# Exponentials, u and normalized x kept in PSUM in a conditioned linear-attention kernel

## The chip, the cores and the metric

The kernel runs on one core of one Trainium2 chip. The metric is device time in microseconds (us); lower is better. Before the change it is 1826.43 us, the median of three runs (1825.11 to 1827.5).

The core's engines each run their own list of instructions in order and meet through semaphores: PE (TensorE, matmuls), DVE (VectorE), ACT (ScalarE), POOL (GpSimd), and SP (SyncE), which here only issues DMAs. SBUF is the working memory, 128 partitions wide; PSUM is the accumulator memory, eight banks of 128 partitions x 512 f32, which PE writes and DVE and ACT can read and write.

## The reference

The batch has 128 elements, each with 128 tokens of 512 features in 16 heads of 32. `cond` has one row of 512 per element and serves both as embedding and as output gate.

```python
xn = layer_norm(x, norm_g, norm_b)
q = softmax(xn @ Wq + bq  by head, over its 32 features)
k = softmax(xn @ Wk + bk  by feature, over the 128 tokens)
v = xn @ Wv + bv
ctx = einsum('bnhd,bnhl->bhdl', k, v)
y = einsum('bnhd,bhdl->bnhl', q, ctx)
scale, shift = split(silu(cond) @ emb_W + emb_b)
h = layer_norm(y, sn_g, sn_b) * (1 + scale) + shift
out = x + cond * (silu(h) @ out_W + out_b)
```

## The kernel before, in words

Each matmul works on f16 pairs: a value is held as a high part and a low part (the rest), and three products (high by high, high by low, low by high) are summed in PSUM, by the helper `three` (L293). So each f32 tensor that enters a matmul is copied to f16 by ACT (`x16`, `q16`, `k16`, `v_hi`, `c_hi`, `s_hi`) and its rest is formed by DVE (x, q, k) or POOL (v, c, s). x, q and k are then turned by DMA transposes (`xT`, `qT`, `kT`).

One batch element b goes through these steps. Normalize x: statistics `xst`, `xmv`, `xve` (DVE), `xrs` = power -1/2 (POOL), `xhat` (DVE, L723), split and transpose. Project: `ps_v` and `ps_q` (tokens on partitions, 12 matmuls of 512 columns each), `ps_k` (features on partitions, 48 of 128 columns). k: `kmx`, `km`, `knb` (DVE, L708 to L714) make the negative maximum per feature, ACT takes `ek` = exp with its sum `ksum` (L486), then k is split. q: `q32` (DVE, L696), maximum `qmx` (L699), `qd` = difference (POOL, L810), `qe` = exp (ACT, L493), `qsum` and its reciprocal `rq` (DVE), `qn` = product (POOL, L799), then q is split. Context: `ps_c` from k and v, times a block mask scaled by 1/ksum (`maskr`, POOL, L789; `ctx32`, DVE, L686), split. y: `ps_y` from q and the context; statistics `yst`, `ymv`, `yve` (DVE), `yrs` (POOL, L821), `ynm` (DVE, L654), `yhat` (ACT, L503), four PE transposes into `ps_yT` (L360), `u32` and `th` = tanh (ACT), `s32` = (th + 1) u (DVE, L691), split (`s_lo`, POOL, L805). Output: `ps_o`, `o1` (DVE), `o2` and `ot` (POOL, L816 and L827), DMA out.

The profile names some tiles by the memory that they lie over: `w_q` on the left of L691 is `s32`, `w_k` on the left of L789 and L686 is `maskr` and `ctx32`, `w_v` is `u32` or `th`, `embw` on the left is `yhat`, `w_o` and `w_q` at L816 and L827 are `o2` and `ot`, and `x`, `q`, `k` are the f16 pairs.

The order of the work is written out by hand. Every engine runs `one(n)` for slots n = -10 to 137; in it stands a list of steps, each for an element n plus or minus an offset, so one slot holds work on some ten elements. `each(n - 2)` is the element two slots behind. Semaphore waits stand ahead of each step, and one for the buffer that it overwrites. PSUM has one bank for each of `ps_k`, `ps_c`, `ps_v`, `ps_q`, `ps_y`, `ps_yT`, `ps_o`; a bank is freed for the next element when its reader has finished. Set-up work (weights, tables) runs ahead of slots -3 to 3.

Of the kernel before, what the change touches and what calls it, by code (L numbers as in the profile page):

```python
# [57 lines left out]
def cond_attention(nc, x, cond, norm_g, norm_b, Wq, bq, Wk, bk, Wv, bv, emb_W, emb_b, sn_g, sn_b,  # L58
                   out_W, out_b, out):
    with ExitStack() as ctx:  # L60
# [226 lines left out]
        def _(pe):  # L287
# [62 lines left out]
            def one(n):  # L350
                for b in each(n):
                    token_proj(b, "v", ps_v, v32_rdy, v_ps)
                for b in each(n - 3):
                    pe.wait_ge(yhat_rdy, b + 1)
                    if b >= 1:
                        pe.wait_ge(u_rdy, b)
                    else:
                        pe.wait_ge(gam_rdy, 1)
                    for d in range(KC):
                        mm = pe.transpose(ps_yT[:, d, :], yhat[:, b % 2, d * P:(d + 1) * P], ident[:, :])  # L360
                    mm.then_inc(yT_ps, 1)
                for b in each(n):
                    token_proj(b, "q", ps_q, q32_rdy, q_ps)
                for b in each(n):
# [10 lines left out]
                for b in each(n - 2):  # L375
                    pe.wait_ge(qT_in[b % 2], 16 * (b // 2 + 1))
                    pe.wait_ge(cl_rdy, b + 1)
                    if b >= 1:
                        pe.wait_ge(yhat_rdy, b)
                    for d in range(KC):  # L380
                        mm = three(ps_y[:, d, :], [(qT[:, b % 2, d, :], qT[:, b % 2, KC + d, :], c_hi[:, b % 2, d, :], c_lo[:, b % 2, d, :])])
                    mm.then_inc(y_ps, 1)
                for b in each(n - 1):
                    pe.wait_ge(kT_in[b % 2], 16 * (b // 2 + 1))
                    pe.wait_ge(vl_rdy, b + 1)
                    if b >= 1:
                        pe.wait_ge(ctx_rdy, b)
                    for d in range(KC):
                        f = slice(d * P, (d + 1) * P)
                        mm = three(ps_c[:, d, :], [(kT[:, b % 2, d, :], kT[:, b % 2, KC + d, :], v_hi[:, b % NV, f], v_lo[:, b % NV, f])])  # L390
                    mm.then_inc(ctx_ps, 1)
                for b in each(n - 3):
# [464 lines left out]
```

## Time and profile before

| what | value |
|---|---|
| median of three runs | 1826.43 us |
| the profiled execution's own time | 1828.36 us |
| its span, first to last instruction | 1826.6 us |
| mean granted PE clock | 0.989 of full speed |
| PE busy | 1626.9 us (89%) |
| DVE busy | 1673.1 us (92%) |
| POOL busy | 1421.0 us (78%) |
| ACT busy | 1133.9 us (62%) |

The busy shares are of the whole span, start-up and run-out included. A busy engine is not always a working one: the length of an instruction runs from its start to its end, and takes in time in which it stood still for an operand. Successive matmuls overlap, so their lengths don't add up; their starts do. The steady part repeats one slot per batch element, and what a slot takes is read from the starts of the same instruction in successive slots.

### The profile page before, as it was taken

How to read it: one execution, taken by the hardware profiler on the slowest of the kernel's cores; microseconds unless marked ns; L12 is line 12 of the kernel's file. 1: busy time of each engine (PE TensorE's matmuls, PEld its weight loads, DVE VectorE, ACT ScalarE, POOL GpSimd, SP SyncE). 2: the span in 40 equal slices, each digit the busy share in tenths (PEclk: the TensorE clock that was granted, in tenths of full speed). 3: DMA queues.
4: the chain of work that ended last, by engine and by line, in shares of the span. 5: the costliest groups of instructions: out<-in, count | busy, mean ns of one | idle time of the engine just before them, and what ended most of it. 6: DMA issues, size and time to landing. Idle time of an engine off the chain costs nothing.

```text
span 1826.6 us, 41955 instructions
## 1 busy us (share of the span) xinstructions
PE 1626.9 (89%) x14453; PEld 1036.4 (57%) x14453; DVE 1673.1 (92%) x3001; ACT 1133.9 (62%) x2725; POOL 1421.0 (78%) x1302
## 2 busy tenths in 40 slices
PE   7598998998999999989989989989989989989994
PEld 5365555655655655555555556556556556556562
DVE  6699999999999999999999999999999999999984
ACT  5366666666666666666666666666666666666663
POOL 1578878878878878878888788788788788788786
PEclk9899999999999999999999999999999999999997
DMA  6355756655655656656656656655656756656653
GB/s 214 64 107 125 144 130 131 148 129 131 146 132 131 144 131 135 140 134 128 145 134 134 138 134 135 140 132 145 132 131 141 136 131 144 132 131 145 121 124 115
DMA packets 482762, 244.99 MB, mean 134 GB/s; under 512 B 413916, under 2 KB 413944, under 8 KB 482552
## 3 DMA queue, kind: packets, MB, share of 16 engines
q1 hardware_dynamic: 482496, 242.30, 59.0%
q8 instruction: 116, 1.90, 0.4%
q14 instruction: 94, 0.77, 0.2%
q10 hardware_dynamic: 56, 0.01, 0.0%
HBM read 108.02 MB, written 33.55 MB: 78 GB/s over the span
## 4 chain that ended last, share of the span: by engine, by line
POOL 34%; DVE 30%; issue 29%; ACT 5%; PE 1%; POOLq 1%; DMA 0%; SPq 0%; DVEq 0%; ACTq 0%
POOL w_o L816 9%; DVE ynm L654 8%; POOL c_lo L802 8%; POOL qd L810 7%; POOL yrs L821 6%; DVE v L672 5%; ACT c_hi L523 4%; DVE w_k L686 4%; DVE xst L657 4%; DVE qsum L676 4%; POOL s_lo L805 3%; DVE xmv L659 1%; DVE k L666 1%; DVE rq L680 0%; ACT w_v L512 0%
## 5 line engine op out<-in xcount | busy, mean ns | idle before, releaser
L486 ACT ACTIVATE ek<-ps_k,knb,qk_fac 128x128 f32<-128x128 f32 x512 | 227.6, 453 | 278.7 <-DVE knb L714 278.7
L293 PE MATMUL ps_k<-xT,w_hi_k 128*128 128x128 f16 x4096 | 356.8, 219 | 0.0
L293 PE MATMUL ps_k<-xT,w_lo_k 128*128 128x128 f16 x2048 | 349.6, 219 | 0.0
L293 PEld LDWEIGHTS ps_k<-xT,w_hi_k 128*128 128x128 f16 x4096 | 320.1, 98 | 30.2
L821 POOL TENSOR_TENSOR yrs<-yve,minus_half 128x1 f32<-128x1 f32 x128 | 117.2, 916 | 280.5 <-DVE yve L733 280.5
L293 PE MATMUL ps_v<-w_hi_v,xT 128*128 128x512 f16 x1024 | 325.8, 379 | 3.8 <-DMA xT<-x 3.0
L293 PE MATMUL ps_q<-w_hi_q,xT 128*128 128x512 f16 x1024 | 325.5, 379 | 0.0
L512 ACT ACTIVATE w_v<-ps_yT,tabs 128x128 f32<-128x128 f32 x512 | 192.8, 457 | 98.9 <-PE ps_yT L360 96.7
L503 ACT ACTIVATE embw<-ps_y,ynm,yrs 128x512 f32<-128x512 f32 x128 | 99.5, 777 | 194.2 <-DVE ynm L654 194.2
L360 PE MATMUL ps_yT<-ident,embw 128*128 128x128 f32 x512 | 84.1, 287 | 147.0 <-ACT embw L503 146.9
L293 PE MATMUL ps_o<-w_hi_o,s_hi 128*128 128x512 f16 x512 | 196.0, 383 | 5.2 <-POOL s_lo L805 5.2
L293 PEld LDWEIGHTS ps_k<-xT,w_lo_k 128*128 128x128 f16 x2048 | 200.4, 98 | 0.0
L802 POOL TENSOR_TENSOR c_lo<-w_k,c_hi 128x512 f16<-128x512 f32 x128 | 178.5, 1395 | 27.8 <-ACT c_hi L523 27.8
L654 DVE SCALAR_TENSOR_TENSOR ynm<-ymv,yrs 128x1 f32<-128x1 f32 x128 | 154.2, 1204 | 45.9 <-POOL yrs L821 45.9
L293 PE MATMUL ps_o<-w_lo_o,s_hi 128*128 128x512 f16 x512 | 195.9, 383 | 0.0
L293 PE MATMUL ps_o<-w_hi_o,s_lo 128*128 128x512 f16 x512 | 195.8, 382 | 0.0
L293 PE MATMUL ps_v<-w_lo_v,xT 128*128 128x512 f16 x512 | 194.1, 379 | 0.0
L293 PE MATMUL ps_q<-w_lo_q,xT 128*128 128x512 f16 x512 | 194.0, 379 | 0.0
L789 POOL TENSOR_TENSOR w_k<-mask,rk 128x512 f32<-128x512 f32 x128 | 185.1, 1446 | 7.7 <-issue 7.7
L293 PEld LDWEIGHTS ps_v<-w_hi_v,xT 128*128 128x128 f16 x1024 | 100.3, 98 | 128.8 <-DMA xT<-x 8.1
L360 PEld LDWEIGHTS ps_yT<-ident,embw 128*128 128x128 f32 x512 | 53.9, 141 | 209.5 <-ACT embw L503 209.1
L816 POOL TENSOR_TENSOR w_o<-w_o,embw 128x512 f32<-128x512 f32 x128 | 162.3, 1268 | 0.4 <-DVE w_o L704 0.3
...
## 6 DMA issues: line engine op xcount, KB each, us to landing
xin<-in_x_dram SPq DMA_DIRECT2D x128, 256.0 KB, 3.2
embw<-in_cond_dram SPq DMA_DIRECT2D x128, 256.0 KB, 3.5
xres<-in_x_dram SPq DMA_DIRECT2D x128, 256.0 KB, 3.7
out_dram<-w_q SPq DMA_DIRECT2D x128, 256.0 KB, 3.2
xT<-x SPq DMA_TRANSPOSE x128, 4.3
...
kT<-k SPq DMA_TRANSPOSE x128, 3.1
qT<-q SPq DMA_TRANSPOSE x128, 3.1
```

Of the source, the lines that this page charges most:

```text
L293: mm = pe.matmul(out_ap, lhsT, rhs, start=(at == 0), stop=(at == total - 1))
L360: mm = pe.transpose(ps_yT[:, d, :], yhat[:, b % 2, d * P:(d + 1) * P], ident[:, :])
L486: e = nc.scalar.activation(ek[:, b % NEK, d, :], ps_k[:, d, :], ACT.Exp, bias=knb[:, b % 2, d:d + 1], scale=qk_fac[:, 1:2], accum_out=ksum ...
L503: nc.scalar.activation(yhat[:, b % 2, :], ps_y[:, :, :], ACT.Identity, bias=ynm[:, b % 2, :], scale=yrs[:, b % 2, :]).then_inc(yhat_rdy, 1)
L512: u = nc.scalar.activation(u32[:, b % 2, c, :], ps_yT[:, c, :], ACT.Identity, bias=tabs[:, b, T_B + c:T_B + c + 1], scale=tabs[:, b, T_G + ...
L654: stt(ynm[:, b % 2, :], ymv[:, b % 2, 0:1], -1.0, yrs[:, b % 2, :], ALU.mult, ALU.mult).then_inc(ynm_rdy, 1)
L672: stt(v32[:, b % 2, :], ps_v[:, :, :].rearrange("p c d -> p (c d)"), v_fac[:, 0:1], bias["v"][:, :], ALU.mult, ALU.add).then_inc(v32_rdy, 1)
L789: tt(maskr[:, b % 2, :, :], mask[:, :, :], rk[:, b % 2, :, :].to_broadcast([P, KC, P]), ALU.mult).then_inc(maskr_rdy, 1)
L802: tt(c_lo[:, b % 2, :, :], ctx32[:, b % 2, :, :], c_hi[:, b % 2, :, :], ALU.subtract).then_inc(cl_rdy, 1)
L810: tt(qd[:, b % 2, :, :], q32[:, b % 2, :, :], qmx[:, b % 2, :, :].to_broadcast([P, H, DH]), ALU.subtract).then_inc(qd_rdy, 1)
L816: tt(o2[:, b % 2, :], o1[:, b % 2, :], gate[:, b % 4, :], ALU.mult).then_inc(o2_rdy, 1)
L821: tt(yrs[:, b % 2, :], yve[:, b % 2, :], minus_half[:, :], ALU.pow).then_inc(yrs_rdy, 1)
```

## The change

The diff does the following.

- `ek`, `qe`, `u32` and `xhat` lose their SBUF tiles. ACT writes exp of k back into `ps_k`, exp of q into `ps_q`, u into `ps_yT`; DVE writes normalized x into a new bank `ps_x`, still with a TENSOR_SCALAR. The splits, `qsum`, `th` and `s32` read these banks.
- `kmx` and `km` go to a small PSUM tile `ps_s`. `ynm` becomes a TENSOR_SCALAR with `yrs` as a per-partition scalar.
- q is split without its 1/sum. POOL's `qn` goes; DVE's new `y32` = y times `rq` takes its place behind the y matmul, from PSUM into SBUF, and `yst` and `yhat` read `y32`.
- To free banks, `ps_c` and `ps_y` become one bank `ps_cy`, which context and y use in turn; `ps_k` is now held until k is split, and `ps_q` until q is split and summed, where each was free at exp or at `q32` before.
- The steps of every engine are put in a new order, with other offsets: k and q are projected one slot behind v (k and q at n - 1), their exp, sums and splits move back too, and the steps of one dependent chain on DVE are laid between those of another.

```diff
-        q32, qd, qe, qn = (sb(name, [P, 2, H, DH]) for name in ("q32", "qd", "qe", "qn"))
+        q32, qd, y32 = (sb(name, [P, 2, H, DH]) for name in ("q32", "qd", "y32"))
...
-        ps_c = bank("ps_c")
+        ps_x = bank("ps_x")
+        ps_cy = bank("ps_cy")
+        ps_s = ctx.enter_context(nc.psum_tensor("ps_s", [P, 2, 2, KC], F32))
...
-        ps_y = bank("ps_y")
...  # PE, ahead of the matmuls into ps_k, ps_cy (context) and ps_q
-                        pe.wait_ge(ek_rdy, b)
+                        pe.wait_ge(kl_rdy, b)
...
+                    if made["y"]:
+                        pe.wait_ge(y32_rdy, made["y"])
...
+                for b in each(n - 1):
+                    if b >= 1:
+                        pe.wait_ge(qsum_rdy, b)
+                    token_proj(b, "q", ps_q, ql_rdy, q_ps)
...  # ACT
-                        e = nc.scalar.activation(ek[:, b % NEK, d, :], ps_k[:, d, :], ACT.Exp, bias=knb[:, b % 2, d:d + 1],
+                        e = nc.scalar.activation(ps_k[:, d, :], ps_k[:, d, :], ACT.Exp, bias=knb[:, b % 2, d:d + 1],
...
-                    nc.scalar.activation(x16[:, b % 2, 0, :], xhat[:, b % 2, :], ACT.Copy).then_inc(xh_rdy, 1)
+                    nc.scalar.activation(x16[:, b % 2, 0, :], ps_x[:, :, :], ACT.Copy).then_inc(xh_rdy, 1)
...
-                    nc.scalar.activation(qe[:, b % 2, :, :], qd[:, b % 2, :, :], ACT.Exp).then_inc(qe_rdy, 1)
+                    nc.scalar.activation(ps_q[:, :, :].rearrange("p c (h d) -> p (c h) d", d=DH), qd[:, b % 2, :, :], ACT.Exp).then_inc(qe_rdy, 1)
...  # DVE
-                    stt(ynm[:, b % 2, :], ymv[:, b % 2, 0:1], -1.0, yrs[:, b % 2, :], ALU.mult, ALU.mult).then_inc(ynm_rdy, 1)
+                    ts(ynm[:, b % 2, :], ymv[:, b % 2, 0:1], yrs[:, b % 2, :], -1.0, ALU.mult, ALU.mult).then_inc(ynm_rdy, 1)
...
-                    ts(xhat[:, b % 2, :], xin[:, b % 4, :], xmv[:, b % 2, 0:1], xrs[:, b % 2, :],
+                    ts(ps_x[:, :, :].rearrange("p c d -> p (c d)"), xin[:, b % 4, :], xmv[:, b % 2, 0:1], xrs[:, b % 2, :],
...
-                    stt(s32[:, b % 2, :, :], th[:, b % 2, :, :], 1.0, u32[:, b % 2, :, :], ALU.add, ALU.mult).then_inc(s_rdy, 1)
+                    stt(s32[:, b % 2, :, :], th[:, b % 2, :, :], 1.0, ps_yT[:, :, :], ALU.add, ALU.mult).then_inc(s_rdy, 1)
...
+                    tt(y32[:, b % 2, :, :], ps_cy[:, :, :].rearrange("p c (h d) -> p (c h) d", d=DH),
+                       rq[:, b % NRQ, :, :].to_broadcast([P, H, DH]), ALU.mult).then_inc(y32_rdy, 1)
...
-                    stt(km1[:, b % 2, :], kmx[:, b % 2, :], qk_fac[:, 1:2], bk_col[:, :], ALU.mult, ALU.add).then_inc(km1_rdy, 1)
-                    dve.wait_ge(km1_rdy, b + 1)
+                    stt(ps_s[:, b % 2, 1, :], ps_s[:, b % 2, 0, :], qk_fac[:, 1:2], bk_col[:, :], ALU.mult, ALU.add).then_inc(km1_rdy, 1)
+                for b in each(n - 3):
+                    dve.wait_ge(ymv_rdy, b + 1)
...  # POOL
-                    tt(qn[:, b % 2, :, :], qe[:, b % 2, :, :], rq[:, b % 2, :, :].to_broadcast([P, H, DH]), ALU.mult).then_inc(qn_rdy, 1)
```

How the order moves is shown at three places. First DVE, in the steady part, from the maximum of k to `ynm`. Before, a chain stands together (`kmx`, `km1`, `knb`; `yst`, `ymv`, `yve`):

```order
L708 TENSOR_REDUCE kmx<-ps_k 128x4
L710 SCALAR_TENSOR_TENSOR km1<-kmx,qk_fac,bk_col 128x4
L714 SCALAR_TENSOR_TENSOR knb<-km1,bk_col 128x4
L717 SCALAR_TENSOR_TENSOR q16<-qn,q16 128x512
L723 TENSOR_SCALAR xhat<-xin,xmv,xrs 128x512
L727 BN_STATS yst<-ps_y 128x6
L729 BN_AGGR ymv<-yst 128x2
L733 TENSOR_SCALAR yve<-ymv,y_eps 128x1
L736 TENSOR_TENSOR x16<-xhat,x16 128x512
L649 RECIPROCAL rk<-ksum 128x4
L654 SCALAR_TENSOR_TENSOR ynm<-ymv,yrs 128x1
```

The same place of DVE now, where `ps_s` is the maximum of k and then `km`:

```order
L712 TENSOR_TENSOR x16<-ps_x,x16 128x512
L715 BN_STATS yst<-y32 128x6
L718 TENSOR_REDUCE ps_s<-ps_k 128x4
L721 BN_AGGR ymv<-yst 128x2
L724 SCALAR_TENSOR_TENSOR ps_s<-ps_s,qk_fac,bk_col 128x4
L729 TENSOR_SCALAR yve<-ymv,y_eps 128x1
L734 SCALAR_TENSOR_TENSOR knb<-ps_s,bk_col 128x4
L737 TENSOR_REDUCE qsum<-ps_q 128x16
L740 SCALAR_TENSOR_TENSOR q16<-ps_q,q16 128x512
L746 SCALAR_TENSOR_TENSOR w32_o<-ps_o,tabs,bias_o 128x512
L648 TENSOR_TENSOR w32_k<-ps_cy,w32_k 128x512
L653 TENSOR_SCALAR ynm<-ymv,yrs 128x1
```

The two chains are now laid into each other, `qsum` stands next to the split of q, and `ctx32` (L648) has come between `o1` (L746) and `ynm`.

Second POOL, one slot before (`w32_k<-mask` is `maskr`, `w32_o` is `o2`, `w32_q<-w32_o,xres` is `ot`):

```order
L805 TENSOR_TENSOR s_lo<-w32_q,s_hi 128x512
L810 TENSOR_TENSOR qd<-q32,qmx 128x512
L816 TENSOR_TENSOR w32_o<-w32_o,embw 128x512
L821 TENSOR_TENSOR yrs<-yve,minus_half 128x1
L827 TENSOR_TENSOR w32_q<-w32_o,xres 128x512
L830 TENSOR_TENSOR v_lo<-v32,v_hi 128x512
L789 TENSOR_TENSOR w32_k<-mask,rk 128x512
L794 TENSOR_TENSOR xrs<-xve,minus_half 128x1
L799 TENSOR_TENSOR qn<-qe,rq 128x512
L802 TENSOR_TENSOR c_lo<-w32_k,c_hi 128x512
```

and POOL's slot now:

```order
L808 TENSOR_TENSOR c_lo<-w32_k,c_hi 128x512
L813 TENSOR_TENSOR qd<-q32,qmx 128x512
L816 TENSOR_TENSOR s_lo<-w32_q,s_hi 128x512
L823 TENSOR_TENSOR w32_k<-mask,rk 128x512
L828 TENSOR_TENSOR xrs<-xve,minus_half 128x1
L831 TENSOR_TENSOR v_lo<-v32,v_hi 128x512
L836 TENSOR_TENSOR yrs<-yve,minus_half 128x1
L799 TENSOR_TENSOR w32_o<-w32_o,embw 128x512
L805 TENSOR_TENSOR w32_q<-w32_o,xres 128x512
```

`qn` is gone, `qd` stands ahead of `s_lo`, and `v_lo` behind `maskr` and `xrs`.

Third PE, around the four transposes of y into `ps_yT`, before:

```order
L293 MATMUL ps_v<-w_lo_v,xT 128x512
L293 MATMUL ps_v<-w_hi_v,xT 128x512
L360 MATMUL ps_yT<-ident,embw 128x128 [waits u_rdy,yhat_rdy]
L360 MATMUL ps_yT<-ident,embw 128x128 x3
L293 MATMUL ps_q<-w_hi_q,xT 128x512 [waits q32_rdy,xT_in1]
```

and the same transposes of PE now:

```order
L289 MATMUL ps_q<-w_lo_q,xT 128x512
L289 MATMUL ps_q<-w_hi_q,xT 128x512
L399 MATMUL ps_yT<-ident,embw 128x128 [waits s_rdy,yhat_rdy]
L399 MATMUL ps_yT<-ident,embw 128x128 x3
L289 MATMUL ps_v<-w_hi_v,xT 128x512 [waits v32_rdy,xT_in0]
```

They stand behind q, at the end of the slot, where they stood between v and q. PE's whole slot is now v, y, k, o, context, q, transposes; it was v, transposes, q, k, y, context, o, with the same matmuls.

## Rows read from the trace of the kernel before

**Rows 1.** Busy us by engine, steady part (PE, PEld, DVE, ACT, POOL)

```profile
800.00:1200.00 400.00, 365.63 (x3295) 232.78 (x3292) 378.12 (x674) 253.81 (x618) 323.04 (x293) 1.00 0.62 136
```

**Rows 2.** Timeline of DVE (start, length): kmx of elements 4 and 127

```profile
105.03 0.69 DVE L708 TENSOR_REDUCE kmx<-ps_k 128x4 f32<-128x512 f32 x1
...
1781.32 0.69 DVE L708 TENSOR_REDUCE kmx<-ps_k 128x4 f32<-128x512 f32 x1 [0.24 <-PE ps_k L293]
```

**Rows 3.** Timeline of PE over one slot, from one ps_v to the next

```profile
1008.90 0.38 PE L293 MATMUL ps_v<-w_hi_v,xT 128*128 128x512 f16 x1
...
1011.27 0.38 PE L293 MATMUL ps_v<-w_hi_v,xT 128*128 128x512 f16 x1
...
1012.85 0.65 PE L360 MATMUL ps_yT<-ident,embw 128*128 128x128 f32 x4 [1.19 <-ACT embw L503]
1013.34 0.38 PE L293 MATMUL ps_q<-w_hi_q,xT 128*128 128x512 f16 x1
...
1022.54 0.38 PE L293 MATMUL ps_v<-w_hi_v,xT 128*128 128x512 f16 x1
```

**Rows 4.** Groups of DVE by line: count, busy us, mean ns, idle before

```profile
L654 DVE SCALAR_TENSOR_TENSOR ynm<-ymv,yrs 128x1 f32<-128x1 f32 x128 | 154.2, 1204 | 45.9 <-POOL yrs L821 45.9
L714 DVE SCALAR_TENSOR_TENSOR knb<-km,bk_col 128x4 f32<-128x4 f32 x128 | 148.8, 1162 | 4.4
L691 DVE SCALAR_TENSOR_TENSOR w_q<-w_v 128x512 f32<-128x512 f32 x128 | 126.7, 990 | 24.6 <-ACT w_v L517 10.5
...
L696 DVE SCALAR_TENSOR_TENSOR q<-ps_q,qk_fac,bias_q 128x512 f32<-128x512 f32 x128 | 94.6, 739 | 0.0
...
L699 DVE TENSOR_REDUCE qmx<-q 128x16 f32<-128x512 f32 x128 | 87.8, 686 | 4.4
...
L686 DVE TENSOR_TENSOR w_k<-ps_c,w_k 128x512 f32<-128x512 f32 x128 | 81.0, 633 | 15.0 <-POOL w_k L789 14.8 <-issue 0.2
...
L723 DVE TENSOR_SCALAR xhat<-xin,xmv,xrs 128x512 f32<-128x512 f32 x128 | 69.4, 542 | 2.0 <-POOL xrs L794 2.0
...
L710 DVE SCALAR_TENSOR_TENSOR km<-kmx,qk_fac,bk_col 128x4 f32<-128x4 f32 x128 | 60.1, 470 | 4.5
...
L562 DVE TENSOR_SCALAR cu<-ps_y 128x512 f32<-128x512 f32 x1 | 0.7, 684 | 0.0
```

**Rows 5.** Timeline of DVE at ynm, with the two instructions behind it

```profile
1010.76 1.21 DVE L654 SCALAR_TENSOR_TENSOR ynm<-ymv,yrs 128x1 f32<-128x1 f32 x1 [0.35 <-POOL yrs L821]
1011.90 0.68 DVE L657 BATCH_NORM_STATS2 xst<-xin 128x6 f32<-128x512 f32 x1
1012.62 0.18 DVE L659 BATCH_NORM_AGGREGATE xmv<-xst 128x2 f32<-128x6 f32 x1
```

**Rows 6.** Timeline of POOL at the same moment

```profile
1010.70 1.26 POOL L827 TENSOR_TENSOR w_q<-w_o,xres 128x512 f32<-128x512 f32 x1
```

**Rows 7.** Timeline of DVE in the start-up, with POOL idle: knb

```profile
50.39 0.16 DVE L714 SCALAR_TENSOR_TENSOR knb<-km,bk_col 128x4 f32<-128x4 f32 x1
```

**Rows 8.** Groups of POOL by line and shape

```profile
L789 POOL TENSOR_TENSOR w_k<-mask,rk 128x512 f32<-128x512 f32 x128 | 185.1, 1446 | 7.7 <-issue 7.7
...
L830 POOL TENSOR_TENSOR v_lo<-v,v_hi 128x512 f16<-128x512 f32 x128 | 150.0, 1172 | 0.0
L805 POOL TENSOR_TENSOR s_lo<-w_q,s_hi 128x512 f16<-128x512 f32 x128 | 148.4, 1160 | 5.7 <-ACT s_hi L528 5.7
...
L810 POOL TENSOR_TENSOR qd<-q,qmx 128x512 f32<-128x512 f32 x128 | 133.9, 1046 | 1.4 <-DVE qmx L699 1.4
...
L794 POOL TENSOR_TENSOR xrs<-xve,minus_half 128x1 f32<-128x1 f32 x128 | 71.5, 558 | 29.0 <-DVE xve L663 21.7 <-issue 7.0
```

**Rows 9.** Groups of ACT by line and shape

```profile
L493 ACT ACTIVATE qe<-qd 128x512 f32<-128x512 f32 x128 | 80.7, 631 | 0.0
L528 ACT ACTIVATE s_hi<-w_q 128x512 f16<-128x512 f32 x128 | 80.7, 630 | 62.3 <-DVE w_q L691 62.2
...
L469 ACT ACTIVATE x<-xhat 128x512 f16<-128x512 f32 x128 | 78.6, 614 | 1.5 <-DVE xhat L723 1.5
```

More of the change, by code:

```diff
@@ L353, in one @@
                 for b in each(n - 3):
[L354 to L358, printed above, removed]
-                    for d in range(KC):
[L360 to L364, printed above, removed]
+                    pe.wait_ge(qT_in[b % 2], 16 * (b // 2 + 1))
+                    pe.wait_ge(cl_rdy, b + 1)
+                    pe.wait_ge(ctx_rdy, made["ctx"])
+                    made["y"] += 1
+                    for d in range(KC):
+                        mm = three(ps_cy[:, d, :], [(qT[:, b % 2, d, :], qT[:, b % 2, KC + d, :], c_hi[:, b % 2, d, :], c_lo[:, b % 2, d, :])])
+                    mm.then_inc(y_ps, 1)
+                for b in each(n - 1):
                     weights(b, "k")
@@ L374, in one @@
                     mm.then_inc(k_ps, 1)
[L375 to L392, printed above, removed]
+                for b in each(n - 4):
                     pe.wait_ge(sl_rdy, b + 1)
@@ L464, in one @@
             def one(n):
-                for b in each(n + 2):
+                for b in each(n + 1):
                     act.wait_ge(xhat_rdy, b + 1)
@@ L468, in one @@
                         act.wait_ge(xT_in[b % 2], 16 * (b // 2))
-                    nc.scalar.activation(x16[:, b % 2, 0, :], xhat[:, b % 2, :], ACT.Copy).then_inc(xh_rdy, 1)
-                for b in each(n):
+                    nc.scalar.activation(x16[:, b % 2, 0, :], ps_x[:, :, :], ACT.Copy).then_inc(xh_rdy, 1)
+                for b in each(n - 4):
+                    act.wait_ge(s_rdy, b + 1)
+                    if b >= 2:
+                        act.wait_ge(o_ps, b - 1)
+                    nc.scalar.activation(s_hi[:, b % 2, :, :], s32[:, b % 2, :, :], ACT.Copy).then_inc(sh_rdy, 1)
+                for b in each(n - 2):
                     act.wait_ge(v32_rdy, b + 1)
@@ new lines, in one @@
+                for b in each(n + 1):
+                    dve.wait_ge(xh_rdy, b + 1)
+                    tt(x16[:, b % 2, 1, :], ps_x[:, :, :].rearrange("p c d -> p (c d)"), x16[:, b % 2, 0, :], ALU.subtract).then_inc(xl_rdy, 1)
+                for b in each(n - 3):
+                    dve.wait_ge(y32_rdy, b + 1)
+                    nc.vector.bn_stats(yst[:, b % 2, :], y32[:, b % 2, :, :].rearrange("p h d -> p (h d)")).then_inc(yst_rdy, 1)
+                for b in each(n - 1):
+                    dve.wait_ge(k_ps, b + 1)
+                    nc.vector.tensor_reduce(ps_s[:, b % 2, 0, :], ps_k[:, :, :], AX.X, ALU.max).then_inc(kmx_rdy, 1)
@@ new lines, in one @@
+                for b in each(n - 3):
+                    dve.wait_ge(yst_rdy, b + 1)
+                    nc.vector.bn_aggr(ymv[:, b % 2, :], yst[:, b % 2, :]).then_inc(ymv_rdy, 1)
+                for b in each(n - 1):
+                    dve.wait_ge(kmx_rdy, b + 1)
+                    stt(ps_s[:, b % 2, 1, :], ps_s[:, b % 2, 0, :], qk_fac[:, 1:2], bk_col[:, :], ALU.mult, ALU.add).then_inc(km1_rdy, 1)
+                for b in each(n - 3):
+                    dve.wait_ge(ymv_rdy, b + 1)
+                    if b >= 2:
+                        dve.wait_ge(yrs_rdy, b - 1)
+                    ts(yve[:, b % 2, :], ymv[:, b % 2, 1:2], y_eps[:, 0:1], None, ALU.add).then_inc(yve_rdy, 1)
@@ new lines, in one @@
+                for b in each(n - 1):
+                    dve.wait_ge(km1_rdy, b + 1)
+                    if b >= 2:
+                        dve.wait_ge(ek_rdy, b - 1)
+                    stt(knb[:, b % 2, :], ps_s[:, b % 2, 1, :], -1.0, bk_col[:, :], ALU.mult, ALU.add).then_inc(knb_rdy, 1)
+                for b in each(n - 2):
+                    dve.wait_ge(qh_rdy, b + 1)
+                    nc.vector.tensor_reduce(qsum[:, b % 2, :, 0], ps_q[:, :, :].rearrange("p c (h d) -> p (c h) d", d=DH), AX.X, ALU.add).then_inc(qsum_rdy, 1)
@@ L700, in one @@
+                for b in each(n - 2):
+                    dve.wait_ge(qh_rdy, b + 1)
+                    stt(q16[:, b % 2, 1, :], ps_q[:, :, :].rearrange("p c d -> p (c d)"), P_SCALE, q16[:, b % 2, 0, :],
+                        ALU.mult, ALU.subtract).then_inc(ql_rdy, 1)
                 for b in each(n - 4):
```

307 lines of the change are left out of this document (144 added, 163 removed).

## The prediction

> **What bounds the kernel now.** I read the busy time of the steady part first: of 400 us DVE is busy 378.1, PE 365.6, POOL 323.0 and ACT 253.8 [rows 1]. DVE has no room left, but PE is not far behind, so it had to be known what a slot costs each of them. The timeline of DVE gives the slot: `kmx` of element 4 starts at 105.03 and that of element 127 at 1781.32 [rows 2], so 1676.3 us / 123 = 13.63 us. The timeline of PE over one slot gives its work: from 1008.90 to 1022.54 is again 13.64 us; the 12th matmul into `ps_v` starts at 1011.27, and as 11 of them took 2.37 us, one takes 0.215 and PE could go on at 1011.49; the transposes start at 1012.85 [rows 3]. PE stands still for 1.36 us there, at a wait for `yhat`, and works 12.28 us. So the slot is DVE's, and 12.28 is the floor that PE sets.
>
> The groups of DVE then show what fills the 13.64 us. Two instructions on 128x1 and 128x4 elements are the costliest of all: `ynm` with 1.204 us and `knb` with 1.162 [rows 4]. That isn't work: with POOL idle `knb` took 0.16 [rows 7]. What they do is seen by laying two engines beside each other: `ynm` starts at 1010.76 and ends at 1011.97, and POOL's product running then started at 1010.70 and ended at 1011.96 [rows 5, 6]. A DVE instruction that reads two SBUF tensors stands until POOL's instruction is over. `km` (0.470) and `s32` (0.990, named `w_q` at L691) read two SBUF tensors too [rows 4]; `q32`, of the same kind as `s32` but with PSUM as one operand, takes 0.739 [rows 4].
>
> **The change part by part, per slot.**
>
> *Waits for POOL inside DVE.* `ynm` becomes a single-tensor instruction. I price it as `xmv`, 0.18 [rows 5], which saves 1.02. `knb` and `km` read PSUM and one SBUF tensor: 0.16 each [rows 7], which saves 1.00 and 0.31. `s32` reads `ps_yT`: 0.739, saves 0.25. Sum -2.58. From both sides: nothing is saved if the pointer scalar or the PSUM operand doesn't avoid the wait (a rival below), and no more than this can be, as only the work is left.
>
> *Added on DVE.* `y32`, a product of PSUM with SBUF as `ctx32` is (0.633) [rows 4]. `xhat` into PSUM: no row writes 512 elements from DVE to PSUM. The nearest rows are the same operation within SBUF, 0.542, and TENSOR_SCALAR out of PSUM, 0.684 [rows 4]; I take the latter, as the port of PSUM is what is new, so +0.14. Together +0.77.
>
> *Waits between DVE's own instructions.* `xst` starts 0.07 before `ynm` ends, as it doesn't need it; `xmv`, which needs `xst`, starts 0.72 after its start, 0.04 past its length of 0.68 [rows 5]. A dependent follower thus costs 0.11 more than an independent one. The new order lays something between in eight such pairs (`xst`-`xmv`, `xmv`-`xve`, `q32`-`qmx`, `qsum`-`rq`, `kmx`-`km`, `km`-`knb`, `yst`-`ymv`, `ymv`-`yve`): -0.88. `ynm`'s own wait for `yrs`, 0.35 [rows 5], goes as well, since `ctx32` and others lie ahead of it now.
> The Trainium skill, in "VectorE: DVE Perf Modes", The DRAIN you can't avoid, has it that a semaphore between chained DVE instructions adds nothing, so that only their number counts; by that the 0.88 is not saved. Rows 5 show 0.11 for one pair, so the measurement decides.
>
> DVE's slot: 13.64 - 2.58 + 0.77 - 0.35 - 0.88 = 10.6 us; without the last term 11.5. Both are under PE's 12.28.
> The same page, in the section on the TRN2 errata, has 62 more DVE cycles at the start of an instruction with a PSUM source than with an SBUF source, about 0.065 us (an estimate from its clock). For seven operands moved this would make it 11.05 instead of 10.6, with PE still longer. The rows show hardly any: `kmx` out of PSUM 0.69, `qmx` out of SBUF 0.686 [rows 2, 4].
>
> *PE.* The same matmuls in another order: 12.28. What is new is that it may have to wait elsewhere, since one bank is held longer for q and for k, and one bank serves context and y. The longest way round that I find is the one on which POOL stands three times. q's matmuls (12 x 0.215 = 2.59) and then `q32` 0.739, `qmx` 0.686, `qd` 1.046, exp 0.631; ACT then has `x16` 0.614 and `s_hi` 0.630 listed, POOL `s_lo` 1.160, `maskr` (`w_k` at L789), `xrs` 0.558 and `v_lo` 1.172; then the context matmuls (a quarter of q's columns, 0.65), and the next q [rows 3, 4, 8, 9]. For `maskr` the row has 1.446, but `qd`, of the same shape and also with a broadcast operand, 1.046: the rest is DVE's two-tensor reads standing in POOL's way, which go. The sum is 11.5 us with 1.046 and 11.9 with 1.446. Eleven handovers at 0.04 [rows 5] are 0.4; successive instructions of one engine overlap by 0.07, five times, -0.35. So this way takes 11.6 to 12.0 us, under PE's 12.28 by 0.3 to 0.7. Where k's bank is concerned, DVE's `kmx` to `knb` now cost about 1.2, and the split of k follows a slot later in DVE's list, with over 2 us of o and context matmuls and all of q behind it on PE. I take it as hidden.
>
> `yhat` no longer ends PE's wait: `ynm` comes at once, and the transposes stand behind q, 2.59 us later than before in PE's list relative to context. What is late next is PE itself. POOL loses `qn`, and its blocked time, so its slot (323.0 / 400 of 13.63, 11.0 us) falls by at least 1.0. ACT stays under 9 us (253.8 / 400 of 13.63 is 8.65). SP issues the same seven DMAs per slot; its transposes wait for the splits of x, q and k in this order and the loads stand behind them, with four buffers each.
>
> *Sum.* For a slot I take 12.35, PE's 12.28 and 0.07 for a wait here or there. Fill: the set-up on slots 0 to 3 is unchanged, so slot 4's `kmx` stays at 105.0, but it is element 3's now, since k is one slot behind; between -10 and +12, most of a slot either way. Then 124 slots to element 127: 1531.4. From there to the end it took 1826.6 - 1781.3 = 45.3 us over six slots; now five are left, so between 37.8 (five sixths) and 45.3, and I take 42. Span 105.0 + 1531.4 + 42 = 1678.4. Around the span the profiled execution had 1828.36 - 1826.6 = 1.8, and the median of the runs lies 1.9 below it: 1678 us, 8% less than before.
>
> **The rivals.**
>
> *A chain becomes the bound* (0.21). The way round computed above is only 0.3 to 0.7 shorter than PE, and two of its steps are new in kind: exp written to PSUM, and `x16` read from it. Every engine takes its list in order, so a late step delays those behind it. For it: PE now waits for `ql`, `kl` and `y32` as well. Against it: DVE has 1.7 us to spare and ACT over 3. With 12.9 us a slot: 105 + 124 x 12.9 + 44 = 1749.
>
> *The change doesn't do what it says* (0.05): `ynm` with two SBUF pointers, or `knb` with PSUM and SBUF, still waits for POOL. Then 1.02 + 1.00 + 0.31 come back, DVE takes 12.9 and the time is again 1749. Against it: `q32` reads PSUM, an SBUF tensor and a pointer with POOL busy four fifths of the time, and its mean is 0.739, with no idle time [rows 1, 4].
>
> *Slower* (0.06): DVE's passes through PSUM are dear. Seven of 512 elements move there (`xhat`, the splits of x, q and k, `s32`, `qsum`, `y32`). If each costs x more than its row, DVE takes 10.6 + 7x, which passes 13.64 from x = 0.43. With x = 0.6 the slot is 14.8 and the time 105 + 1835 + 45 = 1985. For it: no row writes 512 elements from DVE into PSUM, and none has PSUM as the second tensor. Against it: `ctx32` 0.633 and `q32` 0.739 out of PSUM are as short as anything on SBUF [rows 4].
>
> *No change* (0.02): a chain that happens to last 13.6; nothing in the rows points there.
>
> **How the numbers follow.** The forecast has 0.66; its own range is 1655 (12.28 a slot, fill 100, run-out 38: 1661, less a little for a fill that gains more) to 1705. Of the rest the chain matters: half of it lies under 12.85 a slot, 105 + 1593.4 + 45 = 1743. So the range is 1655 to 1745, with the dear side of the chain, the unkept promise and the slower case outside it. A difference of 0.2%, 3.7 us, is about what a measurement of this kernel can tell from none. Faster: 0.66 + 0.21 + 0.05 = 0.92; same 0.02; slower 0.06.
>
> **What would show it.** Right: `ynm`, `knb` and `km` under 0.3 us, `s32` about 0.74; DVE's `kmx` 12.3 to 12.4 us apart; PE without an idle time over 0.2 us in a slot, DVE with 1 to 2 us of waits for PE, most of them ahead of `kmx`, `q32` or `o1`; `maskr` near 1.05. Wrong: `xhat` or a split over 0.8 us (PSUM is dear); PE idle ahead of q, context or o in every slot, with `ql`, `v_lo` or `s_lo` late (a chain); `ynm` ending with POOL's instruction (the wait is kept); a first full slot later than 117.

## The result and the profile after

The changed kernel takes 1680.64 us (median of four runs, 1679.31 to 1685.28); the kernel before, beside it, 1826.97. The ratio is 0.9203 [0.9181, 0.9224], 8% less. The forecast was 1678. The profiled execution has a span of 1677.8 us.

Busy us in the steady part, columns as in [rows 1]:

```profile
800.00:1200.00 400.00, 396.56 (x3614) 257.56 (x3612) 343.48 (x776) 273.20 (x680) 290.07 (x293) 1.00 0.73 151
```

PE went from 365.63 to 396.56 of 400 us, DVE from 378.12 to 343.48, POOL from 323.04 to 290.07. The bound has passed from DVE to PE.

The timeline of DVE after, `kmx` (now written to `ps_s`) of elements 3 and 127, which answers to [rows 2]:

```profile
91.04 0.70 DVE L718 TENSOR_REDUCE ps_s<-ps_k 128x4 f32<-128x512 f32 x1 [0.78 <-PE ps_k L289]
...
1630.12 0.70 DVE L718 TENSOR_REDUCE ps_s<-ps_k 128x4 f32<-128x512 f32 x1
```

The span is thus 91.0 us to element 3, 1539.1 for the 124 steps to element 127 and 47.7 from there to the end; the prediction had 105.0, 1531.4 and 42. A step is 12.41 us on the mean. The commonest is 12.23; of the 122 between elements 4 and 126, 44 are over 12.3, and what these have beyond 12.23 adds up to 24 us.

Groups of DVE after, columns as in [rows 4]:

```profile
L684 DVE TENSOR_SCALAR ps_x<-xin,xmv,xrs 128x512 f32<-128x512 f32 x128 | 103.0, 805 | 0.0
...
L708 DVE TENSOR_TENSOR y<-ps_cy,rq 128x512 f32<-128x512 f32 x128 | 88.5, 692 | 36.8 <-PE ps_cy L289 29.2
...
L699 DVE SCALAR_TENSOR_TENSOR w_q<-w_v,ps_yT 128x512 f32<-128x512 f32 x128 | 86.8, 678 | 9.4 <-ACT w_v L522 9.4
...
L724 DVE SCALAR_TENSOR_TENSOR ps_s<-ps_s,qk_fac,bk_col 128x4 f32<-128x4 f32 x128 | 29.4, 230 | 0.1
L653 DVE TENSOR_SCALAR ynm<-ymv,yrs 128x1 f32<-128x1 f32 x128 | 26.1, 204 | 0.0
...
L734 DVE SCALAR_TENSOR_TENSOR knb<-ps_s,bk_col 128x4 f32<-128x4 f32 x128 | 20.8, 162 | 0.1
```

`ynm` fell from 1.204 us to 0.204, `knb` from 1.162 to 0.162, `km` (L724) from 0.470 to 0.230, `s32` (L699) from 0.990 to 0.678. Normalized x into PSUM (L684) costs 0.805 where it was 0.542. POOL's `maskr`, 1.446 in [rows 8], is quicker too, though nothing in it was changed (in this view it is `w_k<-mask`):

```profile
L823 POOL TENSOR_TENSOR w_k<-mask,rk 128x512 f32<-128x512 f32 x128 | 133.0, 1039 | 0.0
```

DVE now waits for PE. Its timeline over a slot of the common length shows where, with the idle time in brackets:

```profile
840.16 0.75 DVE L746 SCALAR_TENSOR_TENSOR w_o<-ps_o,tabs,bias_o 128x512 f32<-128x512 f32 x1 [0.23 <-PE ps_o L289]
...
843.42 0.75 DVE L672 SCALAR_TENSOR_TENSOR q<-ps_q,qk_fac,bias_q 128x512 f32<-128x512 f32 x1 [0.46 <-PE ps_q L289]
...
849.80 0.70 DVE L718 TENSOR_REDUCE ps_s<-ps_k 128x4 f32<-128x512 f32 x1 [0.79 <-PE ps_k L289]
```

With about 0.1 ahead of `y32` that is 1.6 us, so DVE's own work is 12.23 - 1.6 = 10.6 us. Past the start-up, what PE and its weight loads wait for is in the main one thing (engine, what, for whom: total us, times, longest):

```profile
PE ps_v L289 <- DMA xT<-x: 15.4, 29, 1.4
...
PEld ps_v L289 <- DMA xT<-x: 26.7, 44, 1.6
```

The chain of waits shows how such a long slot comes about (start, length, what):

```profile
111.37 0.60 DVE k L693
...
111.99 1.23 SPq L256
...
113.27 0.57 SPq L262
...
113.90 0.44 SPq L265
...
114.38 0.43 SPq L269
...
114.86 0.45 SPq L275
...
115.47 6.78 DMA xT<-x
...
122.29 2.76 PE ps_v L289 x12
```

SP issues in order. Its transpose of k (L256) waits for DVE's split of k (L693); behind it stand the gate, the store, `xin` and `xres`; only then, 3.5 us after that split, comes the transpose of x, which takes 6.78 us to land here. v's matmuls start the moment it lands.

Which of the two makes a slot long can be read from the timelines and the landings. In 52 of the elements 6 to 125, v's matmuls start within 0.1 us of the landing of xT. In these xT is issued 1.6 us after DVE's split of x, on the mean, and lands 6.27 us later; in the other 68 it is issued 1.6 us after the split as well, but lands in 5.00. So the delay in the queue is the same for both on the mean, and the late slots are those with a slow landing. From the page of the kernel before, and of this one (the last number is the median from issue to landing, in us):

```profile
xT<-x SPq DMA_TRANSPOSE x128, 4.3
...
xT<-x SPq DMA_TRANSPOSE x128, 5.5
```

### The profile page after: what moved, and what is told of

Read it like the earlier page. It is cut to its first block, busy times and chain, and to the rows that moved or that the text cites. A ratio compares the mean times of both kernels' runs of the same rounds, so it can differ in the third digit from the quotient of the medians.

```text
span 1677.8 us, 41708 instructions
## 1 busy us (share of the span) xinstructions
PE 1611.5 (96%) x14453; PEld 1044.2 (62%) x14453; DVE 1390.1 (83%) x3129; ACT 1109.9 (66%) x2725; POOL 1159.0 (69%) x1174
## 4 chain that ended last, share of the span: by engine, by line
PE 68%; DMA 13%; SPq 7%; DVE 6%; issue 4%; POOL 1%; ACT 0%; POOLq 0%; DVEq 0%
PE ps_k L289 15%; PE ps_v L289 15%; PE ps_q L289 15%; PE ps_o L289 14%; DMA xT<-x 12%; PE ps_cy L289 8%; SPq L256 2%; SPq L262 2%; DVE q L672 2%; PE ps_yT L399 2%; DVE ps_x L684 1%; DVE k L693 1%; SPq L269 1%; SPq L265 1%; SPq L275 1%
## 5 line engine op out<-in xcount | busy, mean ns | idle before, releaser
L491 ACT ACTIVATE ps_k<-ps_k,knb,qk_fac 128x128 f32<-128x128 f32 x512 | 218.7, 427 | 299.5 <-DVE knb L734 299.5
L289 PEld LDWEIGHTS ps_k<-xT,w_hi_k 128*128 128x128 f16 x4096 | 314.7, 98 | 1.1 <-issue 0.6
L816 POOL TENSOR_TENSOR s_lo<-w_q,s_hi 128x512 f16<-128x512 f32 x128 | 148.3, 1159 | 229.5 <-ACT s_hi L475 229.5
L805 POOL TENSOR_TENSOR w_q<-w_o,xres 128x512 f32<-128x512 f32 x128 | 162.7, 1271 | 141.7 <-issue 108.8
L515 ACT ACTIVATE ps_yT<-ps_yT,tabs 128x128 f32<-128x128 f32 x512 | 189.0, 429 | 47.4 <-PE ps_yT L399 47.4
L289 PE MATMUL ps_o<-w_hi_o,s_hi 128*128 128x512 f16 x512 | 196.8, 384 | 11.6 <-POOL s_lo L816 11.6
L498 ACT ACTIVATE embw<-y,ynm,yrs 128x512 f32<-128x512 f32 x128 | 104.1, 813 | 143.3 <-DVE ynm L653 143.3
L813 POOL TENSOR_TENSOR qd<-q,qmx 128x512 f32<-128x512 f32 x128 | 134.1, 1048 | 61.0 <-DVE qmx L679 54.0
L718 DVE TENSOR_REDUCE ps_s<-ps_k 128x4 f32<-128x512 f32 x128 | 89.5, 699 | 101.0 <-PE ps_k L289 100.9
L289 PEld LDWEIGHTS ps_q<-w_hi_q,xT 128*128 128x128 f16 x1024 | 100.3, 98 | 106.5 <-issue 1.1
L808 POOL TENSOR_TENSOR c_lo<-w_k,c_hi 128x512 f16<-128x512 f32 x128 | 148.3, 1159 | 25.5 <-ACT c_hi L504 24.9
```

The lines of the kernel that those rows point to most:

```text
L289: mm = pe.matmul(out_ap, lhsT, rhs, start=(at == 0), stop=(at == total - 1))
L491: e = nc.scalar.activation(ps_k[:, d, :], ps_k[:, d, :], ACT.Exp, bias=knb[:, b % 2, d:d + 1], scale=qk_fac[:, 1:2], accum_out=ksum[:, b % ...
L498: nc.scalar.activation(yhat[:, b % 2, :], y32[:, b % 2, :, :], ACT.Identity, bias=ynm[:, b % 2, :], scale=yrs[:, b % 2, :]).then_inc(yhat_ ...
L515: u = nc.scalar.activation(ps_yT[:, c, :], ps_yT[:, c, :], ACT.Identity, bias=tabs[:, b, T_B + c:T_B + c + 1], scale=tabs[:, b, T_G + c:T_ ...
L718: nc.vector.tensor_reduce(ps_s[:, b % 2, 0, :], ps_k[:, :, :], AX.X, ALU.max).then_inc(kmx_rdy, 1)
L805: tt(ot[:, b % 2, :], o2[:, b % 2, :], xres[:, b % 4, :], ALU.add).then_inc(o3_rdy, 1)
```

## The experiments

All times are medians of four runs, ratios those to the kernel before run beside them. Mean slots are steps of `kmx` from element 4 to 127, 12.41 us for the changed kernel.

**ynm alone, in the kernel before.**

```
-  stt(ynm, ymv, -1.0, yrs, ALU.mult, ALU.mult)
+  ts(ynm, ymv, yrs, -1.0, ALU.mult, ALU.mult)
```

> The kernel before with one edit: ynm is the TENSOR_SCALAR of the changed kernel. Theory (a two-tensor read of SBUF stands behind POOL, and DVE sets the slot): ynm 1.20 to 0.2 us, DVE's slot 13.64 to 12.6, which is still over PE's 12.28; 105 + 123 x 12.6 + 45 = 1700 us. Rival (the wait for POOL only moves, since POOL's lengths and DVE's other two-tensor reads shift against each other): km, knb or s32 grow by what ynm loses, slot 13.3 or more, 1785 us or more.

1804.58 us, 0.9881 [0.9867, 0.9896]; mean slot 13.44. Groups of DVE and POOL:

```profile
L691 DVE SCALAR_TENSOR_TENSOR w_q<-w_v 128x512 f32<-128x512 f32 x128 | 170.7, 1333 | 7.6 <-ACT w_v L517 7.6
...
L686 DVE TENSOR_TENSOR w_k<-ps_c,w_k 128x512 f32<-128x512 f32 x128 | 88.3, 690 | 82.0 <-POOL w_k L789 82.0
...
L654 DVE TENSOR_SCALAR ynm<-ymv,yrs 128x1 f32<-128x1 f32 x128 | 27.4, 214 | 45.9 <-POOL yrs L821 45.9
```

```profile
L830 POOL TENSOR_TENSOR v_lo<-v,v_hi 128x512 f16<-128x512 f32 x128 | 211.1, 1649 | 0.0
```

`ynm` lost its 0.99 us, but the slot only 0.2: the rival's outcome, not the theory's 12.6. `s32` (L691) went from 0.990 to 1.333, POOL's `v_lo` from 1.172 to 1.649, and `ctx32` (L686) waits 82.0 us for `maskr` where it waited 14.8 [rows 4]. The two engines now stand in each other's way a little later in the list.

**ynm, km and knb, in the kernel before.** As above, and `kmx` and `km` in a PSUM tile:

```
-  tensor_reduce(kmx, ps_k)          stt(km1, kmx, ...)          stt(knb, km1, ...)
+  tensor_reduce(ps_s[0], ps_k)      stt(ps_s[1], ps_s[0], ...)  stt(knb, ps_s[1], ...)
```

> The kernel before with ynm as TENSOR_SCALAR and with kmx and km in PSUM (ps_s), so that ynm, km and knb read one SBUF tensor; nothing else of the change: same order, same banks, ek, qe, u and xhat in SBUF. Theory (the gain is the small instructions' waits, and PE is the floor): DVE 13.64 - 2.33 = 11.3, under PE's 12.28, slot 12.3 to 12.5, 105 + 123 x 12.4 + 45 = 1675 us, as fast as the changed kernel. Rival (the new order and the separated chains are needed to keep PE fed, since PE waits for yhat in the old order): slot 12.9 to 13.4, 1737 to 1798 us.

1762.17 us, 0.9649 [0.9633, 0.9665]; mean slot 13.11. `knb` fell to 0.161 and `km` to 0.229, but `xhat`, untouched, went from 0.542 to 1.430. Its group, its timeline, and POOL's at the same moment:

```profile
L724 DVE TENSOR_SCALAR xhat<-xin,xmv,xrs 128x512 f32<-128x512 f32 x128 | 183.0, 1430 | 2.0 <-POOL xrs L795 2.0
```

```profile
1011.37 1.50 DVE L724 TENSOR_SCALAR xhat<-xin,xmv,xrs 128x512 f32<-128x512 f32 x1
```

```profile
1010.85 1.72 POOL L817 TENSOR_TENSOR w_o<-w_o,embw 128x512 f32<-128x512 f32 x1
```

The theory's 12.3 to 12.5 fell; the slot lies in the rival's range. `xhat` ends 0.30 us after POOL's product, which is over at 1012.57, and that product itself takes 1.72 instead of 1.27. `xhat` reads only one SBUF tensor, so the prediction's rule (two SBUF tensors) was too narrow. The Trainium skill, GPSIMD Engine Reference, section Specifications, names two kinds of DVE instruction that contend with POOL for SBUF: those with two SBUF inputs, and those in a 2-port mode. This trace agrees: 0.542 us was the shortest row of DVE over 512 elements, and it is the row that stands now.

**The same and u in place.**

```
-  activation(u32, ps_yT, Identity)      stt(s32, th, 1.0, u32, ...)
+  activation(ps_yT, ps_yT, Identity)    stt(s32, th, 1.0, ps_yT, ...)
```

> The kernel before with the edits of e2_small_ops_alone and, as a third, u kept in place in ps_yT, so that s32 reads PSUM; order and all else as before. Theory (what one instruction saves is handed to the next of the same kind: the instruction that then stands behind POOL's is xhat, and xlo after it): s32 falls from 1.33 to 0.70 us, xhat stays at 1.4 and xlo goes up, and of s32's 0.6 us at most half reaches the slot: mean slot 12.8 to 13.1, 1722 to 1760 us. Rival 1 (three of the five kinds of edit are enough, TensorE becomes the bound): mean slot 12.4, 1675 to 1690 us. Rival 2 (in the old order u in place costs more than it gives, since TensorE's transposes now wait for s32): slower than e2_small_ops_alone, over 1765 us.

1712.44 us, 0.9371 [0.9355, 0.9386]; mean slot 12.71, less than the theory's 12.8 and more than the first rival's 12.4. `s32` fell to 0.678. Two DVE groups still stand beside POOL:

```profile
L724 DVE TENSOR_SCALAR xhat<-xin,xmv,xrs 128x512 f32<-128x512 f32 x128 | 183.7, 1435 | 2.0 <-POOL xrs L795 2.0
L718 DVE SCALAR_TENSOR_TENSOR q<-qn,q 128x512 f16<-128x512 f32 x128 | 124.4, 972 | 2.5 <-ACT q L480 2.5
```

The theory had the receiver wrong: it was q's split (both operands in SBUF), not x's, that went from 0.729 in the run before this one to 0.972. Of the 0.65 us that `s32` lost, the slot gained 0.40. The second rival fell. So the slots run 13.63, 13.44, 13.11, 12.71 and, with the rest of the change, 12.41: every edit gave something, none its own price. What share the new order has in the last step these runs don't separate. It has a part: in all three runs DVE still stands idle in every slot, about 0.6 us ahead of `ctx32` for `maskr` and 0.35 ahead of `ynm` for `yrs`, and in the changed kernel both waits are gone.

**ynm back, in the changed kernel.**

> The changed kernel with one edit undone: ynm reads two SBUF tensors again. Theory (PE sets the slot, DVE has over 1 us to spare, and POOL stands idle ahead of ot when ynm comes): no change beyond 0.5%, 1680 us. Rival (yhat, which waits for ynm, has only 0.7 us ahead of the transposes, and ynm is 1 us longer): PE waits 0.3 us a slot, 1717 us.

1683.73 us, 0.9218 [0.9205, 0.9232]; mean slot 12.45, no measurable change, as the theory had it. The group:

```profile
L653 DVE SCALAR_TENSOR_TENSOR ynm<-ymv,yrs 128x1 f32<-128x1 f32 x128 | 38.2, 299 | 0.0
```

The instruction that cost 1.204 us before costs 0.299 here with the same form, since 102 of the 128 start in POOL's idle time ahead of `ot` and take 0.15; the other 26, beside `ot`, take 0.88 on the mean. With DVE off the bound, this price isn't seen in the time.

**One and three more VectorE instructions, in the changed kernel.** Ahead of `kmx`, results unused:

```
+  nc.vector.bn_stats(idle[:, b, 0, :], bias["o"][:, :])      (once, or three times)
```

> The changed kernel with one more VectorE instruction in each slot, a bn_stats over 512 elements of a constant tile (0.68 us by the like of it), ahead of kmx, its result unused. Theory (TensorE is the bound and VectorE has 1.57 us to spare in a slot, most of it just ahead of kmx): no change beyond 0.3%, 1677 to 1686 us; kmx's wait falls from 0.8 to about 0.1 us. Rival (VectorE's chain still sets the slot, its waits being lateness of others that comes back to it): 0.68 us in each of 124 slots, 1765 us.

> As e7_one_more_DVE with three such instructions, 2.05 us in a slot. Theory: VectorE's work is then 10.66 + 2.05 = 12.7 us, more than TensorE's 12.28, so the slot becomes 12.7 to 13.0 us and the time 1718 to 1755 us. Rival (VectorE's chain already sets the slot): 124 x 2.05 more, 1935 us.

One: 1678.0 us, 0.9184 [0.917, 0.9197]. No change, as the theory had it, and `kmx`'s waits fall from 100.9 us to

```profile
DVE ps_s L721 <- PE ps_k L290: 26.4, 125, 1.4
```

Three: 1720.97 us, 0.9418 [0.9404, 0.9432], in the theory's 1718 to 1755 and far from the rival's 1935. The timeline of DVE over one slot:

```profile
1012.10 0.68 DVE L723 TENSOR_REDUCE ps_s<-ps_k 128x4 f32<-128x512 f32 x1
...
1017.37 0.75 DVE L673 SCALAR_TENSOR_TENSOR q<-ps_q,qk_fac,bias_q 128x512 f32<-128x512 f32 x1 [0.23 <-PE ps_q L290]
...
1024.65 0.68 DVE L723 TENSOR_REDUCE ps_s<-ps_k 128x4 f32<-128x512 f32 x1
```

The slot is 12.55 with 0.23 of waiting, so DVE's work is 12.32; less three of 0.59 from start to start, 10.55 us for the kernel's own. This is the forecast's 10.6, measured with DVE as the bound.

**The dependent pairs next to each other.** The kernel with three more instructions, the same instructions in another order:

```
 xst, ..., q32, xmv, qmx, xhat, xve, ...   yst, idle x3, kmx, ymv, km, yve, knb
 becomes
 xst, xmv, xve, ..., q32, qmx, xhat, ...   yst, ymv, yve, idle x3, kmx, km, knb
```

> The kernel of e7_three_more_DVE, in which VectorE sets the slot (12.55 us), with seven of the dependent pairs put next to each other again (xst, xmv and xve; q32 and qmx; yst, ymv and yve; kmx, km and knb), so that nothing of another element stands between them; the work is the same. Theory (each such pair costs VectorE the 0.11 us that the prediction took for it, 0.77 us in a slot, of which q32's wait of 0.24 us may absorb what lies ahead of it): slot 13.1 to 13.3 us, 1780 to 1820 us. Rival (by the Trainium skill, VectorE: DVE Perf Modes, section The DRAIN you can't avoid, the wait on a semaphore adds nothing to a DRAIN that stands there anyway): the order of the same instructions changes nothing, 1715 to 1728 us.

1773.59 us, 0.9703 [0.9687, 0.9719], 0.4% under the theory's range. Timeline of DVE:

```profile
1006.42 0.68 DVE L731 TENSOR_REDUCE ps_s<-ps_k 128x4 f32<-128x512 f32 x1
...
1019.48 0.68 DVE L731 TENSOR_REDUCE ps_s<-ps_k 128x4 f32<-128x512 f32 x1
```

The slot is 13.06 and holds no wait for another engine. Against 12.32 of work that is 0.74 for seven pairs, 0.106 each; the prediction had 0.11. The Trainium skill, VectorE: DVE Perf Modes, section The DRAIN you can't avoid, has it that a semaphore after each of eight copies costs nothing extra. For instructions that need the result of the one before, the measurement here differs: the order alone is worth 53 us.

**xT's transfer first.** In the changed kernel, SP's block for x's transpose moves from the head of the next slot to a place ahead of the store, `xin` and `xres`, so three issues earlier for the same element:

```
 xT(n + 1), qT, kT, gate, store, xin, xres   becomes   qT, kT, gate, xT(n + 2), store, xin, xres
```

> The changed kernel with SP's list alone in another order: the transpose of x is issued ahead of the store of the result and the loads of x (xin, xres) where it stood behind them. In the profile of the changed kernel SP issues it 1.5 us after its data are ready, and PE waits ahead of ps_v for it in some 45 slots. Theory (that lateness is the difference between the mean slot of 12.41 and the common one of 12.23 us): 1680 - 123 x 0.18 = 1658 us, and no wait for xT on PE. Rival (the transposes are late because of the load on the DMA engines, not because of their place): over 1674 us, with the same waits for xT.

1689.74 us, 0.9255 [0.9239, 0.9271]. PE's waits for xT are gone: it is issued 0.24 us after DVE's split of x on the mean (1.6 in the changed kernel) and lands in 3.8 us at the median (5.5). The mean slot is 12.41 all the same; the fill, the time to element 3, is 10 us longer, as the load of `emb_W` now stands behind a transpose and PE waits 16.2 us for it. In the steady part PE waits for `s_lo` instead, and POOL has 190.9 us of waits at `ot` that are put down to "issue". The theory fell as to the time; the rival fell as to the waits.

**Four buffers of ot, with xT first and alone.** I took POOL's wait to be for the store, which `ot` with two buffers must await.

```
-  ot = over(w32["q"], 2 * D, [2, D])
+  ot = sb("ot", [P, 4, D])
```

> The changed kernel with xT's transfer first in SyncE's queue (as e4_xT_first), the product's tile ot with four buffers instead of two, and the load of emb_W and out_W one slot earlier. Theory (TensorE's work is the bound, and what is left over 12.28 us in a slot is lateness of transfers: xT's in the changed kernel, the store's with its two buffers of ot in e4_xT_first): POOL no longer waits for the store, TensorE's waits for s_lo go, the mean step of kmx falls from 12.41 to 12.25 to 12.30 us, and the fill is again 91, so 91 + 124 x 12.27 + 47.7 = 1660 us (1655 to 1667). Rival (the lateness is not a transfer's: the chain of the four engines itself has no slack, and whatever is taken away shows up somewhere else): mean step still 12.38 to 12.42, 1676 to 1681 us.

> The changed kernel with four buffers of ot instead of two, nothing else. Theory: POOL's 108.8 us of waits for the store go, but TensorE waits for xT, not for the store, so its waits for xT stay and the time falls by less than 0.3%: 1676 to 1681 us. Rival (POOL's wait for the store is what makes TensorE late, and xT only comes last): the long slots go, mean step 12.27, 1660 to 1667 us.

With xT first (and the two loads earlier): 1684.13 us, 0.9217 [0.9203, 0.9231], mean slot 12.46, so this theory (12.25 to 12.30) fell too. Alone: 1679.42 us, 0.9193 [0.9177, 0.9208], no change, and POOL's waits at `ot` are as long as in the changed kernel (109.5 us, 64 times, against 108.8). So they weren't for the store. The timelines of SP and POOL with xT first and two buffers of `ot` give the answer:

```profile
1009.20 0.45 SPq L275 DMA_DIRECT2D xres<-in_x_dram  x1
```

```profile
1014.16 1.26 POOL L805 TENSOR_TENSOR w_q<-w_o,xres 128x512 f32<-128x512 f32 x1 [2.46 <-issue]
```

The load issued at 1009.20 is for the very next `ot`, though `xres` has four buffers. The trace has its landing at 1014.04, and POOL starts `ot` 0.12 us later.

**xres one element earlier, with xT first and alone.**

```
-  for b in each(n - 4):      # SP: xres
+  for b in each(n - 3):
```

> The changed kernel with xT's transfer ahead of the store, xin and xres in SyncE's queue (as e4_xT_first), the load of xres one element earlier, the load of emb_W and out_W one slot earlier; ot with its two buffers. Theory: POOL's wait ahead of ot is for xres (in e4_xT_first issued at 1009.20, ot begins at 1014.16), and by way of qd, exp of q, s_hi and s_lo it reaches TensorE; with xres in time POOL's 191 us of waits at ot and TensorE's waits for s_lo go, and xT is in time as well: mean step of kmx 12.25 to 12.30 us, fill 91 to 92, 1658 to 1666 us. Rival (no slack anywhere: the lateness moves to another wait, c_hi, qT or kT): mean step 12.38 or more, 1675 us or more.

> The changed kernel with the load of xres one element earlier, nothing else. Theory: POOL's 109 us of waits at ot go, but TensorE's long slots are waits for xT, whose place in SyncE's queue is the same, so the time stays within 0.4%: 1674 to 1682 us. Rival (POOL's wait at ot makes SyncE's queue late, the store standing ahead of xT's transfer): the waits for xT go as well, mean step 12.27, 1658 to 1668 us.

Alone: 1681.49 us, 0.9195 [0.9179, 0.9211], no change: POOL's waits at `ot` are gone, and PE still waits for xT:

```profile
PE ps_v L289 <- DMA xT<-x: 17.1, 29, 1.2
```

Together (with the two loads earlier): **1657.39 us, 0.9067 [0.9054, 0.9081]**, a hair under the theory's 1658 to 1666. Every step of `kmx` from element 3 to 126 is 12.22 or 12.23 us, and the window of [rows 1] reads

```profile
800.00:1200.00 400.00, 400.00 (x3666) 262.05 (x3664) 348.12 (x785) 276.52 (x687) 296.24 (x296) 1.00 0.73 153
```

PE is busy the whole 400 us. This version beats both kernels. Either edit alone gave nothing: with xT in time PE waited for `s_lo` behind a late `ot`, with `xres` in time it waited for xT, and what the long slots have beyond 12.23 adds up to 23 and 24 us, as much as in the changed kernel. Moving xT ahead alone also lengthened POOL's waits for `xres`, from 108.8 to 190.9 us.

## Why the prediction came out right, and where it did not

The total is within 0.2%, but that is partly luck: three terms of the sum missed and cancel (-14.0, +7.7 and +5.7 us).

- *The bound moves to PE, DVE's slot 10.6.* Right: 10.6 read from the waits, 10.55 measured with DVE loaded until it was the bound. The parts held too: -2.58 for the waits on POOL (`ynm`, `knb`, `km` and `s32` give -1.00, -1.00, -0.24 and -0.31, together -2.55), `y32` 0.692 for 0.633, 0.106 for 0.11 a pair. With the measured prices in place of the booked ones (`xhat` 0.12 and `y32` 0.06 dearer) the sum would come to 10.8, so about 0.2 of the fall is in none of its terms. PSUM as a source cost nothing to speak of: `kmx` out of PSUM 0.699, `qmx` out of SBUF 0.686. So the 11.05 did not come that the prediction had estimated from the longer start out of PSUM in the Trainium skill (VectorE: DVE Perf Modes, the section on the TRN2 errata).
- *`xhat` into PSUM.* Missed: 0.805 for 0.684, past the 0.8 set as a sign of dear PSUM. It stayed one instruction; the splits took 0.68. The Trainium skill, VectorE: DVE Perf Modes, section Why PSUM operands drop a tier, has any operand in PSUM hold an f32 instruction to the single rate. The step from 0.542 to 0.805 agrees with it; the operand in PSUM is the output here.
- *PE 12.28, slot 12.35.* The floor is right: 12.22 in the last experiment. The slot was 12.41, so the term missed by 7.7 us over 124 slots. The step that failed is "SP issues the same seven DMAs per slot", which took the transfers as covered by their buffers. They did not cover that of xT. It stood behind the wait for the split of k and four issues, so it was issued 1.6 us after its data on the mean, and it took 5.5 us at the median to land where it took 4.3 before; in the late slots it was the landing that was longer, 6.27 us against 5.00. With xT ahead of the store and the loads both shrank at once, to 0.24 and 3.8, so what each is worth by itself, and why the landing grew, stays open. So "PE without an idle time over 0.2 us in a slot" is wrong in a third of the slots. The path that I had added up as the longest (11.6 to 12.0) was not the one that was late; the one over SP had not been added up.
- *Run-out.* Wrong: 47.7, outside 37.8 to 45.3. I had scaled it by slots. From the last `kmx` to the end there are 45.3 us before, 43.2 with u in place in the old order, 47.4 in the last experiment, with slots from 13.63 to 12.22: it doesn't go with the slot. I read it as the way of the last elements through all engines; no run tests that.
- *The savings as a sum of prices.* Right for the change as a whole, wrong as a rule: "saves 1.02" for `ynm` was 0.2 of a slot by itself. That the prices add up in the change fits its taking all such instructions away at once, and `xhat` with them, which the sum had booked as a loss of 0.14 alone. Left in SBUF it cost 1.43 in two of the experiments. No run moves `xhat` by itself.
- *The rivals.* A chain at 12.9 a slot, the kept wait and the dear PSUM did not come. The lateness that did come, a transfer's, was not among them.

*Fill*, last. Wrong by 14.0, outside -10 to +12: "slot 4's `kmx` stays at 105.0, but it is element 3's now". Element 3 comes at 91.04, about where it was in the timeline of DVE before:

```profile
92.04 0.68 DVE L708 TENSOR_REDUCE kmx<-ps_k 128x4 f32<-128x512 f32 x1
```

So what k's delay by a slot costs was made up in the set-up slots. The longest step of the fill, from slot 1 to slot 2, is 28.19 us (49.40 to 77.59) before and 19.69 (47.57 to 67.26) now. The timelines of DVE, before and after, show where it begins:

```profile
52.97 0.87 DVE L717 SCALAR_TENSOR_TENSOR q<-qn,q 128x512 f16<-128x512 f32 x1 [2.42 <-ACT q L479]
...
56.63 1.11 DVE L620 SCALAR_TENSOR_TENSOR bet<-ps_o,cols,bet 128x128 f32<-128x128 f32 x4
```

```profile
48.65 1.13 DVE L618 SCALAR_TENSOR_TENSOR bet<-ps_o,cols,bet 128x128 f32<-128x128 f32 x4
```

The set-up step `bet` stood behind q's split, which waited 2.42 us for ACT, and behind `xhat` and x's split; in the new order these lie elsewhere, and `bet` follows `knb` at once, 8.0 us earlier. POOL's set-up step behind it comes at 56.95 instead of 66.10. That "the set-up on slots 0 to 3 is unchanged" held for the list, not for the time. No run tests this by itself.
